# Expert choice from unscaled logits with the last batch split off, w1's scale and a square moved, first expert tile transposed by TensorE

## The chip, the cores and the metric

One core of a Trainium2 chip runs the whole kernel as one program. Its five engines (TensorE, VectorE, ScalarE, GpSimd, SyncE) have queues of their own, work through them in order, and meet at semaphores. The metric is the device time of one execution in microseconds.

## What is computed

A layer with two parts over 8 batches of 512 positions of 256 channels, 4,096 tokens in all:

```python
ah = tanh(a); y = scan(a=ah, b=b * x)             # y[t] = ah * y[t-1] + b * x[t]
x = layernorm(x + y @ w_out.T + b_out)
logits = x @ router_w.T                           # 8 experts
probs = softmax(logits); top_w, top_i = top_k(probs, 2)
comb = one_hot(top_i) weighted by top_w / sum(top_w)
h = gelu(x @ w1[e]); y_e = h @ w2[e]              # 256 -> 1024 -> 256
x = layernorm(x + sum over e of comb[:, e] * y_e)
```

## The kernel before

**First stage, batch by batch (c = 0 to 7, four tiles of 128 tokens each).** TensorE transposes x (`transpose_x`, L511) and multiplies (`project`, L521) so that one PSUM bank of `pool6` holds a tile's residual sum and, in 8 further columns, its router logits before the layer norm; six banks serve the tiles in turn. VectorE runs the recurrence (`scan`, L771), takes the statistics of each tile (`tile_stats`, L780), aggregates two tiles at a time (`aggregate`, L787), and after ScalarE's square root (`deviation`, L641) makes 1/deviation, the shift, and the two tiles' logits times 1/deviation (`scales`, L794). ScalarE then normalises the tiles into `xs` (`normalise`, L647), GpSimd splits `xs` into a high and a low half of 16 bits each (`halves`, L437), and SyncE stores both (`store_xs`, `store_xh`). Between its own steps SyncE loads the weights w1 and w2 of 8 experts, 1 MB each; the last two loads of w2 wait for the last stores, whose places they take.

**Choice and routing.** After every second batch `choose` (L805) takes eight tiles: MAX8 of each, comparisons of the logits with the two largest, ties broken by order, and two one-hot sets `oh12` and their sum `both`. After the last one, VectorE runs a scan over `both` (L854), TensorE counts ranks (L572 to L574), VectorE makes slots from them (L878 to L894), then builds four groups of one-hot tables (L905 to L908), each of which TensorE multiplies with 16 matmuls (L579) into the list of tokens by slot. VectorE makes tables of tiles per expert (L911 to L916), and from the list the index columns `idx` (L927 to L940). `gap`, the difference of the two largest logits, goes through ScalarE's exponential (L703) and makes the two weights of a token (L946 to L949), which SyncE stores as `w_rows` (L374), in runs of four.

**Weights.** Each of w1 and w2 is scaled by one power of two: ScalarE squares and sums each expert's part (`square`, L625, 16 of them), TensorE adds over partitions (`sum_squares`, L563), VectorE derives the scale (`weight_scale`, L858), ScalarE writes the high half of 16 bits (`split_high`, L695), VectorE the low half (`split_low`, L918).

**Expert stage.** Up to 39 tiles of 256 slots, 36 of which hold tokens here. For tile j GpSimd gathers the rows (`gather`, L463, two indirect DMAs) and their weights (`gather_w`, L471), SyncE transposes the gathered rows by DMA into `xgT` (`transpose_g`, L377), TensorE multiplies up (`up`, L584) and, one step later, down (`down`, L602), ScalarE applies Gelu and scales by the weight, VectorE splits Gelu's result, and GpSimd adds the rows to `xs_rows` in DRAM (`scatter`, L481). `skewed` (L42) interleaves these by step: GpSimd's order is gather(s), scatter(s-3), gather_w(s-1). GpSimd reads the number of tiles from SBUF (`tiles_used`, L314) after waiting for the first index column (L496, L497). At the end a second layer norm runs batch by batch.

Everything is ordered by hand: each engine's program is a list in which a step stands where it was written. ScalarE's list after the last batch is: square of w1's expert 7, exponential, square of w2's expert 0, high half of w1's expert 0, squares of w2's experts 1 to 7, high half of w2's expert 0, Gelu. VectorE's is: scan, gap, w1's scale, ranks and slots, one-hots, tables, low half of w1's expert 0, indices, w2's scale, weights, low half of w2's expert 0.

The banks that the change touches: `bank[0..1]` are banks of their own, `bank[2..7]` are `pool6[0..5]`.

## Time and profile before

| | us |
|---|---|
| median of 3 runs | 546.73 (546.14 to 547.59) |
| the profiled execution | 546.1 |
| its span, first to last instruction | 544.0 |
| busy: TensorE matmul | 457.2 (84%) |
| busy: GpSimd | 324.0 (60%) |
| busy: VectorE | 308.7 (57%) |
| busy: ScalarE | 242.1 (45%) |

All runs are whole executions on one core. The span leaves out some 2 us around the instructions. A busy share is a mean over stages: TensorE is busy almost without a break from 119 to 499 us, and much less ahead of that, where the other engines do the routing. "Idle before" in a row is the time that an engine stood still before an instruction, with what released it.

### The profile page before, as it was taken

What the parts mean: (1) busy time and instruction counts of PE and PEld (TensorE: products, weight loads), DVE (VectorE), ACT (ScalarE), POOL (GpSimd) and SP (SyncE); (2) the same over time, 40 slices, a digit from 0 to 9 for tenths busy, and PEclk for the clock granted to TensorE, in tenths of its full rate; (3) what the DMA queues carried; (4) which work ended last, traced back from release to release, by engine and by line L of the source; (5) the groups of instructions that cost most, each with busy time, mean ns of one, the idle gap of its engine ahead of it and who ended that gap; (6) DMA issues with size and microseconds to landing.
All of it is one profiled execution on the core that took longest, in us unless ns stands there. A gap on an engine that the chain in (4) does not pass through costs nothing.

```text
span 544.0 us, 12366 instructions
## 1 busy us (share of the span) xinstructions
PE 457.2 (84%) x3861; PEld 409.5 (75%) x3862; DVE 308.7 (57%) x650; ACT 242.1 (45%) x376; POOL 324.0 (60%) x285
## 2 busy tenths in 40 slices
PE   4998943529998998999999999999999999999100
PEld 4997942418887877888888888888888888888100
DVE  2589879918998863553454355355345435533083
ACT  3565778618665732332432333333233233332064
POOL 4045460162688887677667677667767767755333
PEclk9998985559999999999999999999999999999755
DMA  8989975063234444454354445346345444531494
GB/s 299 334 289 404 405 280 193 9 91 59 31 51 77 78 74 80 69 86 64 72 81 74 77 75 80 69 73 88 61 75 87 67 77 71 85 62 22 77 384 198
DMA packets 75033, 67.01 MB, mean 123 GB/s; under 512 B 47608, under 2 KB 65536, under 8 KB 75008
## 3 DMA queue, kind: packets, MB, share of 16 engines
q1 hardware_dynamic: 56352, 43.04, 26.0%
q0 software_dynamic: 16128, 18.93, 23.1%
q10 hardware_dynamic: 2528, 4.73, 2.4%
q8 instruction: 14, 0.23, 0.2%
q14 instruction: 11, 0.09, 0.1%
HBM read 34.91 MB, written 22.32 MB: 105 GB/s over the span
## 4 chain that ended last, share of the span: by engine, by line
PE 68%; DVE 8%; DMA 7%; ACT 5%; issue 4%; POOL 4%; SPq 1%; ACTq 1%; POOLq 0%; DVEq 0%
PE pool L617 10%; PE pool L615 10%; PE pool L616 10%; PE bank L596 5%; PE bank L597 5%; PE bank L598 5%; PE pool L596 5%; PE pool L597 5%; PE pool L598 5%; DMA arena<-xh_rows,idx 2%; PE pool L536 2%; ACT wbuf L752 2%; DMA arena<-arena 2%; PE pool L531 2%; POOL xs_rows L490 2%
## 5 line engine op out<-in xcount | busy, mean ns | idle before, releaser
L490 POOL DMA_INDIRECT xs_rows<-arena,idx x72 | 120.4, 1673 | 79.8 <-ACT arena L728 61.0
L958 DVE TENSOR_SCALAR arena<-arena,hs 128x512 f16<-128x512 f32 x144 | 70.4, 489 | 169.1 <-ACT arena L719 166.0
L615 PE MATMUL pool<-wbuf,arena 128*128 x576 | 157.0, 273 | 1.1 <-issue 1.1
L616 PE MATMUL pool<-wbuf,arena 128*128 x576 | 157.0, 273 | 0.0
L617 PE MATMUL pool<-wbuf,arena 128*128 x576 | 157.0, 273 | 0.0
L960 DVE SCALAR_TENSOR_TENSOR arena<-arena,hs 128x512 f16<-128x512 f32 x144 | 108.2, 752 | 5.1
L467 POOL DMA_INDIRECT arena<-xh_rows,idx x72 | 73.9, 1027 | 47.8 <-issue 44.7
L596 PE MATMUL bank<-arena,wbuf 128*128 128x256 f16 x288 | 79.6, 276 | 21.6 <-DMA arena<-arena 20.6
L477 POOL DMA_INDIRECT wsl<-w_rows,idx x72 | 84.0, 1167 | 22.8 <-issue 21.0
L728 ACT ACTIVATE arena<-pool,wsl 128x256 f32<-128x256 f32 x72 | 30.3, 471 | 145.6 <-PE pool L617 145.6
L597 PE MATMUL bank<-arena,wbuf 128*128 128x256 f16 x288 | 79.5, 276 | 0.0
L598 PE MATMUL bank<-arena,wbuf 128*128 128x256 f16 x288 | 79.5, 276 | 0.0
L598 PE MATMUL pool<-arena,wbuf 128*128 128x256 f16 x288 | 78.5, 273 | 0.0
L596 PE MATMUL pool<-arena,wbuf 128*128 128x256 f16 x288 | 78.5, 273 | 0.0
L597 PE MATMUL pool<-arena,wbuf 128*128 128x256 f16 x288 | 78.5, 273 | 0.0
L719 ACT ACTIVATE arena<-bank,unz 128x512 f32<-128x512 f32 x72 | 49.4, 687 | 52.4 <-PE bank L598 52.4
L719 ACT ACTIVATE arena<-pool,unz 128x512 f32<-128x512 f32 x72 | 49.5, 687 | 43.7 <-PE pool L598 43.0
L615 PEld LDWEIGHTS pool<-wbuf,arena 128*128 128x128 f16 x576 | 56.4, 98 | 7.9 <-issue 1.4
L616 PEld LDWEIGHTS pool<-wbuf,arena 128*128 128x128 f16 x576 | 56.4, 98 | 6.6
L617 PEld LDWEIGHTS pool<-wbuf,arena 128*128 128x128 f16 x576 | 56.4, 98 | 6.5
L596 PEld LDWEIGHTS bank<-arena,wbuf 128*128 x288 | 28.5, 99 | 26.6 <-issue 22.9
L920 DVE SCALAR_TENSOR_TENSOR wbuf<-wbuf,ws 128x2048 f16<-128x2048 f32 x16 | 37.0, 2345 | 2.7 <-ACT wbuf L698 2.5
(155 smaller groups left out, 591.7 us busy)
## 6 DMA issues: line engine op xcount, KB each, us to landing
wbuf<-L_ffn_w SPq DMA_DIRECT2D x16, 1024.0 KB, 8.4
arena<-L_attn_x SPq DMA_DIRECT2D x8, 512.0 KB, 4.9
xh_rows<-wbuf SPq DMA_DIRECT2D x8, 512.0 KB, 5.1
wbuf<-xs_rows ACTq DMA_DIRECT2D x8, 512.0 KB, 6.8
out<-wbuf SPq DMA_DIRECT2D x8, 512.0 KB, 2.7
xs_rows<-arena SPq DMA_DIRECT2D x4, 512.0 KB, 7.5
xs_rows<-wbuf SPq DMA_DIRECT2D x4, 512.0 KB, 7.9
arena<-xh_rows,idx POOLq DMA_INDIRECT x72, 2.8
```

What stands on the lines that cost most here:

```text
L467: nc.gpsimd.indirect_dma_start(out=xg[u][:, q, :], out_offset=None, in_=xh_rows, in_offset=column(0, j, q)).then_inc(xg_loaded[u], 16)
L477: nc.gpsimd.indirect_dma_start(out=wsl[u][:, q:q + 1], out_offset=None, in_=w_rows, in_offset=column(1, j, q)).then_inc(wsl_loaded[u], 16)
L490: nc.gpsimd.indirect_dma_start(out=xs_rows, out_offset=column(2, j, q), in_=ys[u][:, q, :], in_offset=None, compute_op=ALU.add).then_inc(y ...
L596: pe.matmul(o, w_hi, x_hi, start=(dc == 0), stop=False)
L597: pe.matmul(o, w_hi, x_lo, start=False, stop=False)
L598: last = pe.matmul(o, w_lo, x_hi, start=False, stop=(dc == DC - 1))
L615: pe.matmul(o, hh[u][:, hc, c], w_hi, start=(hc == 0), stop=False)
L616: pe.matmul(o, hh[u][:, hc, c], w_lo, start=False, stop=False)
L617: last = pe.matmul(o, hl[u][:, hc, c], w_hi, start=False, stop=(hc == HC - 1))
L719: act.activation(g[:, q, :], bank[q][:, :], ACT.Gelu, scale=unz[:, 0:1]).then_inc(gelu_done, 1)
L958: dve.tensor_scalar(hi, g[:, q, :], hs[:, 0:1], None, ALU.mult).then_inc(hh_done, 1)
L960: dve.scalar_tensor_tensor(out=lo, in0=g[:, q, :], scalar=hs[:, 0:1], in1=hi, op0=ALU.mult, op1=ALU.subtract).then_inc(h_ready, 1)
```

## The change

- `scales` no longer multiplies logits; `copy_logits` copies them from PSUM as they are, and `choose` works on the copies. 1/deviation goes into one table `rstd_all` for all tiles. `gap` is multiplied by it after the subtraction.
- `choose` takes a number of tiles. Batches 6 and 7 have a choice each: that of batch 6 stands before batch 7's statistics, that of batch 7 before the statistics of its last tile. The second half of batch 7's `scales` stands after the ranks, with `gap` behind it.
- In ScalarE's list the square of w1's expert 6 moves behind the last normalisation, the squares of w2's experts 0 to 5 ahead of w1's first high half, and those of experts 6 and 7 behind it.
- w1's scale moves on VectorE from before the ranks to behind the tables, w1's first low half from there to behind the indices, and waits until GpSimd has issued the first two gathers. TensorE forms w1's sum behind the ranks.
- GpSimd writes the table `iota_r` before batch 6's halves instead of after, and reads the number of tiles before it waits for the indices.
- The first tile's gathered rows are transposed by eight TensorE transposes into two PSUM banks, and copied to `xgT` by ScalarE, behind its last square; SyncE leaves that tile out. w2's sum stands behind these transposes on TensorE.
- VectorE waits for fewer stores and halves before the one-hot tables.

```diff
+    CH = B // 2 + 1
...
+        firstT = [bank[5 + q].bitcast(F16).rearrange("p (c t) -> p c t", c=4 * DC) for q in range(2)]
...
+        eqs = [carve(desk, at, [GT, E]) for _ in range(4)]
+        rstd_all = sb("rstd_all", [P, NT], F32)
...
             def transpose_g(j, u, half):
+                if isinstance(j, int) and j == 0:
+                    return
                 apart(sp, xg_loaded[u], 32 * (half + 1))
                 if later(j):
                     apart(sp, up_done, 4 * (j - 1))
...
+            nc.gpsimd.tensor_copy(ident16[:, :], ident[:, :])
             nc.gpsimd.tensor_copy(r_aug[:, 0, 0:P], ident[:, :])
...
-            for c in range(B - 1):
+            for c in range(B):
+                if c == B - 2:
+
+                    pool.wait_ge(xT_done, 2 * c + 2)
+                    nc.gpsimd.iota(iota_r, pattern=[[1, P], [0, NH]], base=0, channel_multiplier=0, **loose
+                                   ).then_inc(consts_made, 1)
                 halves(c)
-            pool.wait_ge(xT_done, 2 * B)
-            nc.gpsimd.iota(iota_r, pattern=[[1, P], [0, NH]], base=0, channel_multiplier=0, **loose
-                           ).then_inc(consts_made, 1)
-            halves(B - 1)
...
                     nc.gpsimd.indirect_dma_start(
                         out=xg[u][:, q, :], out_offset=None, in_=xh_rows, in_offset=column(0, j, q)
                         ).then_inc(xg_loaded[u], 16)
+                if isinstance(j, int) and j == 0:
+                    pool.sem_inc(first_out, 1)
...
             for r in range(HR):
                 pool.wait_ge(xh_stored[r], 16 * (B // HR))
+            pool.wait_ge(tables_ready, 1)
+            tiles = tiles_used(pool)
             pool.wait_ge(route_ready, 1)
-            tiles = tiles_used(pool)
             skewed(pool, NJ, [(0, gather), (3, scatter), (1, gather_w)], first=NJ - LAST, last=LAST, there=tiles)
...
             def sum_squares(m):
                 pe.wait_ge(sq_done, (m + 1) * E)
-                pe.matmul(bank[2][:, m * E:(m + 1) * E], ones32, sq[:, m, :], start=True, stop=True
+                pe.matmul(bank[4][:, m * E:(m + 1) * E], ones32, sq[:, m, :], start=True, stop=True
                           ).then_inc(sum_done, 1)
 
             pe.wait_ge(consts_made, 1)
-            sum_squares(0)
-            pe.wait_ge(both_ready, B // 2 + 1)
-            ranks = bank[3][:, 0:E * NT]
-            pe.matmul(bank[3][:, E * NT:E * NT + E], ones16[:, :], incl[:, :, NT - 1], start=True, stop=True)
+            pe.wait_ge(both_ready, CH + 1)
+            ranks = bank[1][:, 0:E * NT]
+            pe.matmul(bank[1][:, E * NT:E * NT + E], ones16[:, :], incl[:, :, NT - 1], start=True, stop=True)
             pe.matmul(ranks, from16[:, :], flat(both), start=True, stop=False)
             pe.matmul(ranks, ones16[:, :], flat(incl), start=False, stop=True).then_inc(rank_done, 1)
 
+            pe.wait_ge(norm_done, NT - 5)
+            sum_squares(0)
             for h in range(NPART):
                 pe.wait_ge(onehot_ready, h + 1)
                 for n in range(NH):
                     last = pe.matmul(bank[0][:, 0:NQ], row1h[h][:, :, n], col1h[h][:, :, n],
                                      start=(h == 0 and n == 0), stop=(h == NPART - 1 and n == NH - 1))
             last.then_inc(place_done, 1)
+
+
+            pe.wait_ge(norm_done, NT)
+            pe.wait_ge(xg_loaded[0], 32)
+            for q in range(SUB):
+                for dc in range(2 * DC):
+                    last = pe.transpose(firstT[q][:, dc, :], xg[0][:, q, dc * P:(dc + 1) * P], ident16[:, :])
+                last.then_inc(firstT_done, 1)
             sum_squares(1)
...
                 act.wait_ge(scaled, 2 * c + h + 1)
                 for i in (2 * h, 2 * h + 1):
                     act.activation(xs[c % SR][:, i, :].rearrange("p (c q) -> p c q", c=DC), res_of(FT * c + i), ACT.Identity,
-                                   bias=shift[u][:, i:i + 1], scale=rstd[u][:, i:i + 1]).then_inc(norm_done, 1)
+                                   bias=shift[u][:, i:i + 1], scale=rstd_all[:, FT * c + i:FT * c + i + 1]).then_inc(norm_done, 1)
...
                     copy_xT(c + 1)
                 if c >= 1:
                     normalise(c - 1, 1)
-                    square(0, c - 1, w1_loaded)
+                    if c < B - 1:
+                        square(0, c - 1, w1_loaded)
                 deviation(c, 0)
                 normalise(c, 0)
                 deviation(c, 1)
             normalise(B - 1, 1)
+            square(0, E - 2, w1_loaded)
...
             square(0, E - 1, w1_loaded)
             act.wait_ge(gap_done, 1)
             act.activation(gap[:, :], gap[:, :], ACT.Exp, scale=1.0 / XS).then_inc(exp_done, 1)
-            square(1, 0, w2_loaded)
+            for e in range(E - 2):
+                square(1, e, w2_loaded)
             act.wait_ge(ws_ready, 1)
             act.wait_ge(res_done, NT)
             split_high(0, 0)
-            for e in range(1, E):
+            for e in range(E - 2, E):
                 square(1, e, w2_loaded)
+            for q in range(SUB):
+                act.wait_ge(firstT_done, q + 1)
+                act.activation(xgT[0][:, :, q * P:(q + 1) * P], firstT[q][:, 0:2 * DC, :], ACT.Copy
+                               ).then_inc(xgT_ready[0], 16)
             act.wait_ge(ws_ready, 2)
             act.wait_ge(dump_ready, 16)
             split_high(1, 0)
...
+            def copy_logits(c, h):
+                t = FT * c + 2 * h
+                dve.wait_ge(res_done, t + 2)
+                dve.tensor_copy(lg[:, t:t + 2, :], pool6[:, t % RB:t % RB + 2, P:P + E]).then_inc(lg_copied, 1)
+
             def scales(c, h):
                 u, t = c % 2, slice(2 * h, 2 * h + 2)
+                r = rstd_all[:, FT * c + 2 * h:FT * c + 2 * h + 2]
                 dve.wait_ge(std_done, 2 * c + h + 1)
-                link(dve.reciprocal(rstd[u][:, t], std[u][:, t]))
-                dve.scalar_tensor_tensor(out=shift[u][:, t], in0=mv[u][:, t, 0], scalar=-1.0, in1=rstd[u][:, t],
-                                         op0=ALU.mult, op1=ALU.mult)
-                r = (FT * c + 2 * h) % RB
-                dve.tensor_tensor(lg[:, c * FT + 2 * h:c * FT + 2 * h + 2, :], pool6[:, r:r + 2, P:P + E],
-                                  rstd[u][:, t].unsqueeze(2).to_broadcast([P, 2, E]), ALU.mult
-                                  ).then_inc(scaled, 1)
-
-            def choose(t0):
-                tiles = slice(t0, t0 + GT)
-                dve.wait_ge(scaled, t0 // 2 + GT // 2)
-                for t in range(t0, t0 + GT):
+                link(dve.reciprocal(r, std[u][:, t]))
+                dve.wait_ge(lg_copied, 2 * c + h + 1)
+                dve.scalar_tensor_tensor(out=shift[u][:, t], in0=mv[u][:, t, 0], scalar=-1.0, in1=r,
+                                         op0=ALU.mult, op1=ALU.mult).then_inc(scaled, 1)
+
+            def choose(t0, n):
+
+                tiles = slice(t0, t0 + n)
+                eq1, eq2, eq1r, eq2r = (v[:, 0:n, :] for v in eqs)
+                order = rev[:, 0:n, :]
+                dve.wait_ge(lg_copied, (t0 + n) // 2)
+                for t in range(t0, t0 + n):
                     last = dve.max(mx8[:, t, :], lg[:, t, :])
                 link(last)
-                dve.tensor_tensor(eq1, lg[:, tiles, :], mx8[:, tiles, 0:1].to_broadcast([P, GT, E]), ALU.is_equal)
-                link(dve.tensor_tensor(eq2, lg[:, tiles, :], mx8[:, tiles, 1:2].to_broadcast([P, GT, E]),
+                dve.tensor_tensor(eq1, lg[:, tiles, :], mx8[:, tiles, 0:1].to_broadcast([P, n, E]), ALU.is_equal)
...
-                link(dve.tensor_tensor(eq2r, eq2, rev[:, :, :], ALU.mult))
...
-                                       k12[:, 0, :].unsqueeze(2).to_broadcast([P, GT, E]), ALU.is_equal))
...
             dve.memset(base[:, 0:1], 0.0)
             for dc in range(DC):
                 scan(0, dc)
-            for c in range(B):
-                if c + 1 < B:
-                    scan(c + 1, 0)
-                    scan(c + 1, 1)
+            for c in range(B - 1):
+                scan(c + 1, 0)
+                scan(c + 1, 1)
                 tile_stats(c, 0)
                 tile_stats(c, 1)
+                copy_logits(c, 0)
                 aggregate(c, 0)
                 tile_stats(c, 2)
                 scales(c, 0)
                 tile_stats(c, 3)
+                copy_logits(c, 1)
                 aggregate(c, 1)
                 scales(c, 1)
                 if c % 2 == 1:
-                    choose((c - 1) * FT)
-
-            dve.wait_ge(both_ready, B // 2)
+                    choose((c - 1) * FT, GT)
+
+
+            c = B - 1
+            choose((c - 1) * FT, FT)
+            tile_stats(c, 0)
+            tile_stats(c, 1)
+            copy_logits(c, 0)
+            aggregate(c, 0)
+            tile_stats(c, 2)
+            scales(c, 0)
+            copy_logits(c, 1)
+            choose(c * FT, FT)
+            dve.wait_ge(both_ready, CH)
             dve.tensor_tensor_scan(out=flat(incl), data0=flat(keep), data1=flat(both), initial=0.0,
                                    op0=ALU.mult, op1=ALU.add).then_inc(both_ready, 1)
-            dve.tensor_tensor(gap[:, :], mx8[:, :, 1], mx8[:, :, 0], ALU.subtract).then_inc(gap_done, 1)
+            tile_stats(c, 3)
+            aggregate(c, 1)
 
...
+                link(dve.tensor_reduce(t, bank[4][:, m * E:(m + 1) * E], AX.X, ALU.max))
...
-            weight_scale(0)
-            dve.tensor_scalar(unz[:, :], pow2[:, 0:1], 1.0 / (S_TOP * XS), None, ALU.mult)
-            dve.tensor_scalar(hs[:, :], ipow2[:, 0:1], S_TOP / 16, None, ALU.mult)
             dve.wait_ge(rank_done, 1)
             few = slot[:, :, 0:NT // 2]
-            cnt = bank[3][:, E * NT:E * NT + E]
-            ranks = bank[3][:, 0:E * NT].rearrange("p (e t) -> p e t", e=E)
+            cnt = bank[1][:, E * NT:E * NT + E]
+            ranks = bank[1][:, 0:E * NT].rearrange("p (e t) -> p e t", e=E)
             link(dve.tensor_tensor(few, tile_k[:, :, :], cnt.unsqueeze(2).to_broadcast([P, E, NT // 2]), ALU.is_lt))
             link(dve.tensor_reduce(nt[:, :], few, AX.X, ALU.add))
+            scales(c, 1)
+            link(dve.tensor_tensor(gap[:, :], mx8[:, :, 1], mx8[:, :, 0], ALU.subtract))
+            dve.tensor_tensor(gap[:, :], gap[:, :], rstd_all[:, :], ALU.mult).then_inc(gap_done, 1)
             link(dve.tensor_scalar(nt[:, :], nt[:, :], 1.0, None, ALU.max))
             link(dve.tensor_tensor_scan(out=base[:, 1:E], data0=one_e[:, 1:E], data1=nt[:, 0:E - 1], initial=0.0,
                                         op0=ALU.mult, op1=ALU.add))
...
             dve.wait_ge(consts_made, 2)
-            for r in range(SR):
-                dve.wait_ge(xs_stored[r], 16 * (B // SR))
-            dve.wait_ge(lo_done, B)
+            dve.wait_ge(res_done, NT)
+            dve.wait_ge(xs_stored[0], 16 * (B // SR))
+            dve.wait_ge(lo_done, B - SR + 1)
...
-            split_low(0, 0)
+            weight_scale(0)
+            dve.tensor_scalar(unz[:, :], pow2[:, 0:1], 1.0 / (S_TOP * XS), None, ALU.mult)
+            dve.tensor_scalar(hs[:, :], ipow2[:, 0:1], S_TOP / 16, None, ALU.mult)
             dve.wait_ge(place_done, 1)
             found = bank[0][:, 0:NQ]
...
             dve.tensor_tensor(idx[:, 2, :], tok[:, :], vd[:, :], ALU.add).then_inc(route_ready, 1)
 
+            dve.wait_ge(first_out, 1)
+            split_low(0, 0)
             weight_scale(1)
```

## Rows read from the trace of the kernel before

**Rows 1.** The page: chain that ended last, by engine, and median us to landing of two transfers.

```profile
PE 68%; DVE 8%; DMA 7%; ACT 5%; issue 4%; POOL 4%; SPq 1%; ACTq 1%; POOLq 0%; DVEq 0%
...
wbuf<-L_ffn_w SPq DMA_DIRECT2D x16, 1024.0 KB, 8.4
...
arena<-xh_rows,idx POOLq DMA_INDIRECT x72, 2.8
```

**Rows 2.** Chain in order of time, 60 to 160 us: start us, us, what.

```profile
82.66 0.69 DVE desk L854
...
88.76 0.82 DVE arena L905
...
100.98 2.26 DVE wbuf L920
...
104.34 0.25 DVE idx L935
...
106.34 1.20 POOL arena L467
...
107.85 5.67 DMA arena<-xh_rows,idx
...
118.65 0.39 PE bank L596
```

**Rows 3.** Timeline of VectorE, 71 to 85 us: start us, us, instruction, count.

```profile
71.71 0.75 DVE L785 BATCH_NORM_STATS2 stats<-pool 128x6 f32<-128x256 f32 x2
...
77.25 0.64 DVE L809 MAX8 desk<-desk 128x8 f32<-128x8 f32 x8
...
84.72 0.28 DVE L878 TENSOR_TENSOR desk<-tile_k,pool 128x128 f32<-128x128 f32 x1
```

**Rows 4.** Timeline of VectorE, 29 to 34 us: the first choice, its first and last operation.

```profile
30.25 0.64 DVE L809 MAX8 desk<-desk 128x8 f32<-128x8 f32 x8
...
33.00 0.84 DVE L824 TENSOR_TENSOR desk<-desk 128x64 f16<-128x64 f16 x1
```

**Rows 5.** Timeline of GpSimd, 72 to 140 us.

```profile
72.92 1.17 POOL L444 CAST wbuf<-wbuf 128x512 f16<-128x512 f32 x2 [4.66 <-ACT wbuf L654]
...
80.07 2.27 POOL L449 TENSOR_TENSOR wbuf<-wbuf 128x512 f16<-128x512 f32 x2
...
109.13 2.48 POOL L467 DMA_INDIRECT arena<-xh_rows,idx  x1 [0.30 <-issue]
...
114.00 0.94 POOL L477 DMA_INDIRECT wsl<-w_rows,idx  x1 [1.14 <-DMA w_rows<-wab]
...
139.55 2.49 POOL L490 DMA_INDIRECT xs_rows<-arena,idx  x1 [13.59 <-ACT arena L728]
```

**Rows 6.** Timeline of ScalarE, 77 to 101 us.

```profile
77.25 1.02 ACT L654 ACTIVATE wbuf<-pool,shift,rstd 128x256 f32<-128x256 f32 x2 [0.51 <-DVE desk L801]
...
80.18 1.28 ACT L703 ACT_TABLE_LOAD   x1
...
85.52 1.99 ACT L698 ACTIVATE wbuf<-wbuf,ws 128x2048 f16<-128x2048 f32 x1
...
97.90 1.92 ACT L629 ACTIVATE wbuf<-wbuf 128x2048 bf16<-128x2048 f32 x1
...
100.00 1.92 ACT L629 ACTIVATE wbuf<-wbuf 128x2048 bf16<-128x2048 f32 x1
```

**Rows 7.** Timeline of TensorE, 91 to 128 us: one-hot matmuls, second expert tile.

```profile
91.61 10.70 PE L579 MATMUL bank<-arena 128*128 128x78 f16 x64 [7.56 <-DVE arena L908]
...
127.20 0.28 PE L596 MATMUL bank<-arena,wbuf 128*128 128x256 f16 x1 [0.93 <-issue]
```

**Rows 8.** Timeline of SyncE's queue, 84 to 128 us: last loads, weights' store.

```profile
85.03 1.01 SPq L335 DMA_DIRECT2D wbuf<-L_ffn_w  x2
107.80 0.99 SPq L374 DMA_DIRECT2D w_rows<-wab  x2
```

**Rows 9.** Waits of TensorE, 150 to 500 us: in total, times, longest.

```profile
PE bank L596 <- DMA arena<-arena: 4.6, 3, 2.4
```

21 lines of the change are left out of this document (13 added, 8 removed).

## The prediction

> **What bounds the kernel now.** I began with the chain that ended last, by engine [rows 1]: most of it is TensorE, in the 36 expert tiles, and the change leaves their code alone except for the first. So the chain in order of time comes next [rows 2]. Until TensorE starts the first tile at 118.65 us, the end is set by a string of VectorE work: the choice of experts ends and a scan starts at 82.66, the one-hot tables start at 88.76, w1's low half of expert 0 stands at 100.98, the first index column is ready at 104.58 (104.34 + 0.24). Then GpSimd issues two gathers (106.34 and 107.85), the second lands 5.67 us after its issue, at 113.52, and 5.13 us more go to two DMA transposes before TensorE starts. From there the work is nearly gapless: of 350 us TensorE waits 4.6 us in three places [rows 9]. So a microsecond gained before 118.65 should be one at the end, unless the next resource is late. I read VectorE, GpSimd and ScalarE around the last batch one after the other [rows 3 to 6], then TensorE and SyncE [rows 7, 8].
>
> **The change part by part**, in times of the profiled execution (546.1 us, span 544.0; 0.6 below the median of 546.73).
>
> *Copies of the logits* replace the multiplications one for one (0.17 us each, the same shape); they stand before an aggregation, but the scale's signal comes one small operation earlier. At nothing in batches 0 to 6. The same for the additional 16-bit identity, ahead of constants that nobody waits for.
>
> *The last batch.* VectorE reached batch 7's statistics at 71.71 and the choice only at 77.25 [rows 3], with waits for deviations that ScalarE had behind a square. Now it first chooses for batch 6. A choice for eight tiles without disturbance takes 2.75 us to its last operation and some 0.25 for that, 3.0 [rows 4]; for four, between half and all of that. Four of eight MAX8 go (0.32), and nine operations lose half of 64 columns: I take 2.4. The row shows more for the disturbed one: at the last choice the same string took 5.4 us, from 77.25 to the scan at 82.66, beside GpSimd's halves, which ended at 80.07 + 2.27 = 82.34 [rows 2, 3, 5]. GpSimd's halves of batch 6 begin at 72.92, last 3.4 us and meet the new choice. So 2.4 to 4.8; I take 4.8, the like case: statistics start at 76.5.
> The Trainium skill (SBUF — State Buffer, section "SBUF: two separate sides") says that VectorE with two SBUF inputs and a GpSimd operation lock each other out of a shared pair of ports for a whole instruction. By that rule up to all of 3.4 us could be lost at each meeting of the two; the sum here goes by the rows.
>
> From 76.5: two statistics 0.75 [rows 3], copy and aggregation 0.4, ScalarE's deviation 0.3, reciprocal and shift 0.35, second logits copy 0.1 (the last four are small operations of 0.1 to 0.3 us): 1.9, to 78.4. Choice of batch 7 with GpSimd idle, since its halves now wait for a normalisation that comes later: 2.4, to 80.8. Scan 0.7: 81.5. In its place before, it ended at 83.35. The ranks then went to TensorE, and VectorE used them at 84.72, having done w1's scale meanwhile [rows 3]; without it the matmuls (about 0.7) limit: 82.25. From there to the one-hots took 4.04 (84.72 to 88.76). Added are a reciprocal, a shift and two operations of the gap: 0.6. GpSimd's halves of batch 7 now fall beside this stretch: 0 to 3.4, I take 1.0 as half of that stretch reads PSUM or one input. One-hots start at 82.25 + 5.65 = 87.9, against 88.76.
>
> *w1's scale and low half behind the tables.* Four one-hot groups take 10.8; after the last, TensorE needs 16 of its 64 matmuls, a quarter of 10.7 = 2.7 [rows 7], beside which the tables (1.4) and w1's scale (1.4) fit. Then 1.4 to the first index column (from 103.17, the end of the low half, to 104.58). 87.9 + 10.8 + 2.7 + 1.4 = 102.8, against 104.58: the low half's 2.3 no longer stands there.
>
> *First gathers.* The register load, moved ahead of the wait, leaves of the 1.76 us between index and gather some 0.3 (bounds 0.1 and 1.1). Gathers at 103.1 and 104.4. The median gather lands after 2.8 us [rows 1]; this one took 5.67, and its rival in time was the store of the weights, issued at 107.80 with pieces of 16 bytes [rows 8], seen landed by 114.00 [rows 5]. That store now comes 5 us or more after the gathers, and VectorE's low half waits for them too: beside it the third gather took 2.48 us [rows 5]. Bounds 2.8 and 5.67, I take 2.8: landed at 107.2.
>
> *TensorE's transposes.* No row shows a 16-bit transpose; the nearest are the one-hot matmuls, 10.7 / 64 = 0.17 each. Eight: 1.3; the first four done at 107.9, all by 108.5 (bounds: half and twice that). The Trainium skill (TensorE: Matmul & The Clock Gate, "Part 4: PE-mode transpose") gives about 390 ns for one in isolation; by that eight would take 3.1 us and the sum 0.9 more.
>
> *ScalarE.* From the scaled signal at 82.25 + 0.6 + 0.35 = 83.2: normalise two tiles 1.1; then ten squares (two of w1, eight of w2), 2.10 each as from 97.90 to 100.00: 21.0; table load and exponential 1.5; high half 1.9 [rows 6]. It is free at 108.7, later than the first four transposes. Two copies of 512 columns: 256 cost 0.51, so 0.5 to 1.0 each, I take 0.65. Done at 110.0. TensorE starts the first tile at 110.2: **8.4 us earlier**. ScalarE sets it, 1 us ahead of the gather's path. The last loads of w2 wait for the last store of batch 7; they were issued at 85.03 [rows 8], and GpSimd's last halves, 82.34 before, now end near 88.5: issue at 91.5. The median of these loads lands after 8.4 us [rows 1], so at 100; their squares come at 104.5. Covered by 4.5.
>
> *What is late next.* The second tile started 8.55 after the first, when all four Gelus were done: 118.75. w2's scale, waiting for the tenth square (about 109.0), then weights: 0.6 + 2.7, so the store's issue at 112.3 to 113.3, and SyncE keeps order: the DMA transposes of tile 1 stand behind. 5.13 from there: 118.4, in time by 0.3, if the store's small packets don't hold them; if they do, the 6.2 us from its issue to 114.00 are spent first: 118.5 + 3.6 = 122.1. GpSimd has the same store before the third tile's gather: 118.5 + four issues (4.7) + 2.8 − 1 + 5.1 = 130.1, against 129.3 wanted. I count 0.5 for both. After that the shift is kept: GpSimd's first scatter waited 13.59 us for ScalarE [rows 5], so the queue isn't bound there.
>
> Sum: −8.4 + 0.5 = −7.9; 546.1 − 7.9 = **538.2 us**.
>
> **Rivals.**
> *The store of the weights holds the second tile* (queue order on SyncE). For it: the store is issued only 5 to 6 us before that tile is due, before 10.9 us ahead of the first. Against: no gather runs beside the store any more, so it may land sooner than after 6.2. Price 3.4: 541.6. Chance 0.17.
> *The first gather stays slow*: 5.67 belongs to it and not to the store. Landed at 110.1, transposed 111.4, copied 112.1: first tile at 112.3, 540.3. Chance 0.13.
> *No collision of VectorE and GpSimd*: the new choice takes 2.4, the scaled signal moves to 80.8 and with it ScalarE's string and the gather's: 535.8. Chance 0.12; rows 3 and 5 speak against it.
> *Slower: w2's last loads.* The tenth square precedes the copies in ScalarE's order, so all waits if the loads are late. The load begins only when the last halves are stored. It decides once the loads land after 104.5 and turns the sign once they land after 112.5: 21 us from their issue at 91.5, against a median of 8.4. With 25 us: 550. Chance 0.04.
> *Nothing gained*: the 8 us are given back where TensorE follows GpSimd's gathers (three waits, 4.6 us, between 150 and 500). Against: these waits count from the first scatter, which moves along. 546. Chance 0.04.
>
> **How the numbers follow.** Forecast 0.50 (own range 536.5 to 540), the others as above. About 0.3% (1.6 us) is what a measurement can tell. Faster 0.50 + 0.17 + 0.13 + 0.12 = 0.92, same 0.04, slower 0.04. Range 535.3 to 541.8: from just below the no-collision case (535.8, by the lower bound of the copies) to just above the held second tile (541.6); no gain, slower, and combinations of the bounds beyond either end are left out, some 2 in 10.
>
> **What would show it.** First up-projection matmul at 110 (109 to 111.5), released by ScalarE's copy and not by a DMA; one-hots starting near 88; first index near 103; a first gather that lands in under 3 us; ten squares without a gap until 108.7; the second tile 8.5 after the first. Wrong: a first matmul later than 113, w2's loads seen as the releaser of a square, a wait of over 1 us before the second or third tile, or waits of over 7 us in the rest of the expert stage.

## The result, and the profile after

The changed kernel takes 540.05 us (median of 4 runs, 539.14 to 540.52), beside 546.93 for the kernel before in the same comparison: a ratio of 0.9862, with a 95% interval of 0.9837 to 0.9888, or 7.5 us (6.1 to 8.9) of 546.93. The forecast was 538.2, its range 535.3 to 541.8. The profiled execution took 539.75 us, with a span of 537.9. One execution among all that follow, of e2_halves3, took 1705.73 us for a reason that its record doesn't show, and is left out of the figures.

The total is near. The steps that make it up are not, and the rows show it. First the chain that ended last, by engine, on the page of the changed kernel:

```profile
PE 65%; DVE 10%; ACT 7%; DMA 6%; issue 6%; POOL 5%; ACTq 1%; SPq 0%; POOLq 0%; DVEq 0%
```

It looks like that of [rows 1]. The timeline of VectorE in the changed kernel (start us, us, instruction, count) tells more:

```profile
61.43 1.26 DVE L806 TENSOR_TENSOR_SCAN arena<-th,bank 128x512 f32<-128x512 f32 x1
...
67.74 0.37 DVE L845 MAX8 desk<-desk 128x8 f32<-128x8 f32 x4
...
72.43 0.75 DVE L815 BATCH_NORM_STATS2 stats<-pool 128x6 f32<-128x256 f32 x2
...
74.30 0.37 DVE L845 MAX8 desk<-desk 128x8 f32<-128x8 f32 x4
...
76.82 0.69 DVE L902 TENSOR_TENSOR_SCAN desk<-keep,desk 128x256 f16<-128x256 f32 x1
...
78.31 0.29 DVE L924 TENSOR_TENSOR desk<-tile_k,bank 128x128 f32<-128x128 f32 x1 [0.20 <-PE bank L587]
...
80.45 1.99 DVE L935 TENSOR_TENSOR desk<-desk 128x256 f32<-128x256 f16 x2
...
83.65 1.04 DVE L942 CAST slr<-slr_i 128x64 f16<-128x64 int32 x1
...
84.83 0.81 DVE L955 TENSOR_TENSOR arena<-arena,slj 128x1248 f16<-128x1248 f16 x1
...
99.56 0.24 DVE L987 SCALAR_TENSOR_TENSOR idx<-va,vn 128x78 uint32<-128x78 f32 x1
100.42 2.35 DVE L970 SCALAR_TENSOR_TENSOR wbuf<-wbuf,ws 128x2048 f16<-128x2048 f32 x1
```

The last batch's work, which began with its statistics at 71.71 [rows 3], now begins with batch 6's choice at 67.74. That choice took 4.69 us (67.74 to 72.43), and from there to the one-hot tables it is 12.40 more, at 84.83. So from the start of this stretch to the one-hots it is 17.09 us, against 88.76 − 71.71 = 17.05 before [rows 2, 3]. The one-hots start 3.93 us earlier, and every bit of it was there before this stretch began. The first index column stands at 99.80, 14.97 after the one-hots, instead of at 104.58.

TensorE's expert tiles (the value in brackets is its idle time, and what ended it):

```profile
105.52 1.01 PE L603 MATMUL pool<-ident,arena 128*128 128x128 f16 x8 [7.18 <-DMA arena<-xh_rows,idx]
...
107.58 0.39 PE L619 MATMUL bank<-arena,wbuf 128*128 128x256 f16 x1 [0.71 <-ACT arena L738]
...
118.22 0.28 PE L619 MATMUL bank<-arena,wbuf 128*128 128x256 f16 x1 [3.26 <-DMA arena<-arena]
...
131.59 0.28 PE L619 MATMUL bank<-arena,wbuf 128*128 128x256 f16 x1 [1.05 <-DMA arena<-arena]
```

The first tile starts at 107.58 instead of 118.65: 11.07 us earlier. The second, at 118.22 instead of 127.20 [rows 7], is 8.98 earlier, and the third only 6.10 (131.59 against 137.69). At the end 6.35 are left (546.1 − 539.75, the two profiled executions). Five of eleven microseconds are given back by the third tile. The chain in order of time, 100 to 120 us, shows the first of two givers:

```profile
101.61 3.77 DMA arena<-xh_rows,idx
...
109.41 0.37 SPq L381
...
109.82 7.65 DMA w_rows<-wab
...
117.73 0.30 POOL wsl L490
```

The store of the weights is issued at 109.41 and lands at 117.47. On SyncE the DMA transposes of the second tile stand behind it, and on GpSimd the gather of the weights stands in front of the third tile's rows. GpSimd's timeline of the changed kernel shows what that does:

```profile
117.73 3.04 POOL L490 DMA_INDIRECT wsl<-w_rows,idx  x1 [11.61 <-DMA w_rows<-wab]
...
123.34 0.94 POOL L478 DMA_INDIRECT arena<-xh_rows,idx  x1 [0.30 <-issue]
...
133.69 1.64 POOL L503 DMA_INDIRECT xs_rows<-arena,idx  x1 [0.30 <-issue]
```

The wait of 1.14 us [rows 5] has grown to 11.61, and that of 13.59 before the first scatter is gone. From 117.73 on GpSimd issues one indirect DMA behind the other, with no idle time above 0.31 us before the next, until the one at 176.79: it has become the bound of the early expert stage.

The second giver is the clock. In these windows (us from start to end; width; busy us and instructions of TensorE's matmuls, its weight loads, VectorE, ScalarE and GpSimd; granted clock; DMA share; GB/s) TensorE stands still from 114.96 to 118.22, and then runs for most of four microseconds near the lower of its two levels (1.2 GHz, a granted clock of 0.5), with half as many matmuls in a window as afterwards:

```profile
116.00:118.00 2.00, 0.00 (x0) 0.00 (x0) 1.72 (x4) 2.00 (x2) 0.27 (x1) 1.00 0.04 4
118.00:120.00 2.00, 1.78 (x10) 1.33 (x11) 2.00 (x2) 1.47 (x1) 2.00 (x1) 0.62 0.00 0
120.00:122.00 2.00, 2.00 (x12) 1.43 (x11) 2.00 (x1) 0.69 (x1) 1.70 (x2) 0.53 0.01 0
122.00:124.00 2.00, 2.00 (x21) 1.80 (x19) 1.90 (x5) 0.69 (x1) 1.70 (x2) 1.00 0.01 0
```

From the second to the third tile it took 13.37 us, against 10.49 before. Of the 2.9 us, 1.05 are the wait before the third tile, and the rest is of the size of the slow clock: the two windows hold 10 and 12 matmuls, the next one alone 21. The same comes once more, before the sixth tile:

```profile
166.04 0.28 PE L619 MATMUL bank<-arena,wbuf 128*128 128x256 f16 x1 [2.69 <-DMA arena<-arena]
```

```profile
166.00:168.00 2.00, 1.96 (x11) 1.43 (x12) 0.00 (x0) 0.00 (x0) 1.39 (x3) 0.57 0.01 0
```

From 168 to 170 it is 12 matmuls at 0.58. So each of these two waits costs nearly 2 us of clock beside itself.

### The profile page after: what moved, and what is told of

Its sections match the earlier page's. It is cut to its first block, busy times and chain, and to the rows that moved or that the text cites. A ratio compares the mean times of both kernels' runs of the same rounds, so it can differ in the third digit from the quotient of the medians.

```text
span 537.9 us, 12415 instructions
## 1 busy us (share of the span) xinstructions
PE 459.3 (85%) x3869; PEld 410.5 (76%) x3870; DVE 310.0 (58%) x661; ACT 243.9 (45%) x378; POOL 328.9 (61%) x286
## 4 chain that ended last, share of the span: by engine, by line
PE 65%; DVE 10%; ACT 7%; DMA 6%; issue 6%; POOL 5%; ACTq 1%; SPq 0%; POOLq 0%; DVEq 0%
PE pool L638 10%; PE pool L639 10%; PE pool L640 10%; PE bank L619 5%; PE bank L621 5%; PE bank L620 5%; PE pool L621 5%; PE pool L620 5%; PE pool L619 5%; ACT wbuf L782 2%; POOL wsl L490 2%; POOL arena L478 2%; DMA w_rows<-wab 1%; POOL xs_rows L503 1%; DMA arena<-xh_rows,idx 1%
## 5 line engine op out<-in xcount | busy, mean ns | idle before, releaser
L503 POOL DMA_INDIRECT xs_rows<-arena,idx x72 | 117.5, 1632 | 67.5 <-ACT arena L758 48.5
L490 POOL DMA_INDIRECT wsl<-w_rows,idx x72 | 85.1, 1181 | 33.2 <-issue 21.3
L478 POOL DMA_INDIRECT arena<-xh_rows,idx x72 | 79.9, 1109 | 37.1 <-issue 21.6
L619 PE MATMUL bank<-arena,wbuf 128*128 128x256 f16 x288 | 81.1, 282 | 7.7 <-DMA arena<-arena 7.0
L621 PE MATMUL bank<-arena,wbuf 128*128 128x256 f16 x288 | 81.1, 282 | 0.0
L620 PE MATMUL bank<-arena,wbuf 128*128 128x256 f16 x288 | 80.9, 281 | 0.0
## 6 DMA issues: line engine op xcount, KB each, us to landing
wbuf<-L_ffn_w SPq DMA_DIRECT2D x16, 1024.0 KB, 10.5
xs_rows<-arena SPq DMA_DIRECT2D x4, 512.0 KB, 11.3
```

What stands on the lines that cost most here:

```text
L478: nc.gpsimd.indirect_dma_start(out=xg[u][:, q, :], out_offset=None, in_=xh_rows, in_offset=column(0, j, q)).then_inc(xg_loaded[u], 16)
L490: nc.gpsimd.indirect_dma_start(out=wsl[u][:, q:q + 1], out_offset=None, in_=w_rows, in_offset=column(1, j, q)).then_inc(wsl_loaded[u], 16)
L503: nc.gpsimd.indirect_dma_start(out=xs_rows, out_offset=column(2, j, q), in_=ys[u][:, q, :], in_offset=None, compute_op=ALU.add).then_inc(y ...
L619: pe.matmul(o, w_hi, x_hi, start=(dc == 0), stop=False)
L620: pe.matmul(o, w_hi, x_lo, start=False, stop=False)
L621: last = pe.matmul(o, w_lo, x_hi, start=False, stop=(dc == DC - 1))
```

## The experiments

Twelve kernels ran, in three comparisons, each with its own runs of the kernel before (medians 546.52, 545.61 and 546.3). Ratios are to those, in brackets their 95% intervals; kernels of different comparisons are set side by side by their ratios.

**Unscaled logits alone (e1_unscaled).** The kernel before with only this part of the change:

```diff
-                dve.tensor_tensor(lg[:, c * FT + 2 * h:...], pool6[:, r:r + 2, P:P + E],
-                                  rstd[u][:, t]..., ALU.mult).then_inc(scaled, 1)
+            def copy_logits(c, h):
+                dve.wait_ge(res_done, t + 2)
+                dve.tensor_copy(lg[:, t:t + 2, :], pool6[:, ...]).then_inc(lg_copied, 1)
...
+            dve.tensor_tensor(gap[:, :], gap[:, :], rstd_all[:, :], ALU.mult).then_inc(gap_done, 1)
```

> The kernel before with the unscaled logits alone: copies instead of multiplications, the table of 1/deviation, the gap multiplied afterwards; order, choices of eight tiles and all else as before. Theory 1 (the first stage's 3.9 us of the changed kernel come from here: the choice starts some 0.2 us sooner after each second batch, and the choice after batch 3 then ends before GpSimd's halves begin, 3.2 instead of 5.15 us): the scan of batch 7 starts near 61.5 to 62.5 instead of 65.89, the one-hot tables near 85 instead of 88.76, the total 3 to 4.5 us shorter, near 543. Theory 2 (they come from GpSimd's table moved ahead of batch 6's halves or from the splitting of the last batch): the scan of batch 7 within 0.5 us of 65.89, total within 1 us of before.

Measured: 540.18 us, ratio 0.9868 [0.9841, 0.9894]. This one part is worth as much as the whole change. The choice stands where I expected it, and the total is lower than expected: the one-hots start at 84.20 and the first tile at 114.39, 4.6 and 4.3 us earlier than before, and the profiled execution, the slowest of the four, took 542.18, 3.9 less. The medians are 6.3 apart; the rows don't show where the other two come from. The choice after batch 3 in the kernel before, on VectorE and on GpSimd, whose halves of 16 bits run beside it:

```profile
45.34 0.65 DVE L809 MAX8 desk<-desk 128x8 f32<-128x8 f32 x8
...
48.50 0.96 DVE L822 TENSOR_TENSOR desk<-rev,k 128x64 f16<-128x64 f32 x1
49.49 1.28 DVE L824 TENSOR_TENSOR desk<-desk 128x64 f16<-128x64 f16 x1
```

```profile
46.97 1.17 POOL L444 CAST wbuf<-wbuf 128x512 f16<-128x512 f32 x2 [2.40 <-ACT wbuf L654]
48.22 2.27 POOL L449 TENSOR_TENSOR wbuf<-wbuf 128x512 f16<-128x512 f32 x2
```

And the same in e1_unscaled, VectorE, then GpSimd:

```profile
44.09 0.64 DVE L814 MAX8 desk<-desk 128x8 f32<-128x8 f32 x8
...
46.57 0.23 DVE L827 TENSOR_TENSOR desk<-rev,k 128x64 f16<-128x64 f32 x1
...
47.27 2.37 DVE L778 TENSOR_TENSOR_SCAN arena<-th,bank 128x512 f32<-128x512 f32 x2
```

```profile
46.62 1.21 POOL L446 CAST wbuf<-wbuf 128x512 f16<-128x512 f32 x2 [3.03 <-ACT wbuf L656]
```

The choice comes 1.25 us earlier, GpSimd's halves only 0.35. They wait for a normalisation that stands behind this operation of ScalarE, and that one now waits for TensorE:

```profile
44.38 1.26 ACT L640 ACTIVATE arena<-bank,ab 128x512 f32<-128x512 f32 x2 [0.60 <-PE bank L519]
```

Before, the last two operations of the choice ran beside GpSimd's subtraction and took 0.96 and 1.28 us; the choice took 5.15, from 45.34 to the next scan at 50.49. In e1_unscaled the first of the two takes 0.23 us, and the choice 3.18. In the changed kernel it is 3.19. The ledger of VectorE from the scan of batch 2 to the scan of batch 7, where the changed kernel is 65.89 − 61.43 = 4.46 us ahead: 0.58 are there at batch 2's scan (24.42 against 23.84), 0.40, 1.96 and 0.57 come at the three choices of eight tiles, and 0.95 in the five stretches between, each 0.1 to 0.3 shorter (of the 4.46, 0.49 are lost again before batch 6's choice). The first 0.58 belong to the execution and not to the edit: e2_halves3, without the edit, has this scan at 23.89.

**Only the collision in the choice of batch 3 taken away (e2_halves3).** The kernel before, with GpSimd's halves of batch 3 held back until that choice is made:

```diff
             for c in range(B - 1):
+                if c == 3:
+                    pool.wait_ge(both_ready, 2)
                 halves(c)
```

> The kernel before with one wait more: GpSimd holds the halves of batch 3 until the choice after batch 3 is made; nothing else differs. Theory 1 (collision of the two engines is what makes that choice 5.15 us long): the choice takes 3.0 to 3.3 us, the scan that followed at 50.49 starts near 48.4 to 48.7, and the total is 1.5 to 2 us shorter. Rival (the choice's last operations are slow for another reason, their 16-bit rows for instance, or the time is given back by halves that are now 2 us late for their buffers): the choice stays over 4.5 us, or the scan of batch 7 stays at 65.9.

Measured: 542.36 us (four executions), 0.9917 [0.9883, 0.995]. VectorE, then GpSimd:

```profile
44.79 0.65 DVE L811 MAX8 desk<-desk 128x8 f32<-128x8 f32 x8
...
47.55 0.44 DVE L826 TENSOR_TENSOR desk<-desk 128x64 f16<-128x64 f16 x1
47.69 2.37 DVE L778 TENSOR_TENSOR_SCAN arena<-th,bank 128x512 f32<-128x512 f32 x2
```

```profile
48.05 1.17 POOL L444 CAST wbuf<-wbuf 128x512 f16<-128x512 f32 x2 [4.04 <-DVE desk L826]
```

The choice takes 2.90 us without GpSimd beside it, and the one-hots start at 85.41 instead of 88.76. Of these 3.35 us, 0.53 were there at batch 2's scan, before the edit could act, 2.25 come from this choice, and 0.57 from the one after batch 5, which took 2.89 instead of 3.46. One wait on another engine, in one batch, gives about two thirds of what e1 gives (4.2 of 6.3 us, with wide intervals), and more than the 1.5 to 2 that I had expected. The Trainium skill (SBUF — State Buffer, section "SBUF: two separate sides") says that VectorE with two SBUF inputs and a GpSimd operation that reads SBUF exclude each other from a shared pair of ports for a whole instruction; the last operation here, 1.28 us beside the subtraction and 0.44 without it, agrees.

**SyncE's order (e3_sp_order).** The changed kernel, with the second tile's DMA transposes ahead of the store of the weights:

```diff
             sp.wait_ge(route_ready, 1)
+            transpose_g(1, 1, 0, True)
+            sp.wait_ge(wab_ready, 1)
+            ... the store of w_rows, moved here ...
             skewed(sp, NJ, [(0, transpose_g)], last=LAST, there=tiles_used(sp))
```

> The changed kernel with SyncE's DMA transposes of the second tile ahead of its store of the weights. Theory 1 (the second tile waited 3.26 us because its transposes stood behind the store in SyncE's queue): the second tile starts at 115.9 to 116.2 instead of 118.22, at the full clock. But the third tile's gather stands on GpSimd behind the gather of weights, which waits for the same store, so the third tile still starts at 131.5 to 133, with a wait of 4 to 6 us before it, and the total stays within 1 us of 539.75 or is up to 1.5 longer. Rival (the second tile's start is what all later tiles follow): the third tile starts 2 to 4 us earlier, near 128, and the total is 2 to 4 us shorter than that of the changed kernel. If the transposes were slow in themselves, the second tile stays near 118.

Measured: 539.56 us, 0.987 [0.9844, 0.9896]: nothing at the end. The second tile started at 115.05 without a wait for a DMA, 3.2 us earlier than in the changed kernel, and the third at 129.56, after a longer wait:

```profile
129.56 0.28 PE L619 MATMUL bank<-arena,wbuf 128*128 128x256 f16 x1 [3.85 <-DMA arena<-arena]
```

TensorE's waits for DMA transposes between 100 and 500 us (in total, times, longest) say the same, first for the changed kernel, then for e3_sp_order:

```profile
PE bank L619 <- DMA arena<-arena: 7.0, 3, 3.3
```

```profile
PE bank L619 <- DMA arena<-arena: 8.1, 4, 3.9
```

**Both orders (e4_both_orders), and GpSimd's alone (e5_pool_order).** GpSimd gathers the third tile's rows before the first tile's weights; e4 has SyncE's order of e3 as well:

```diff
-            skewed(pool, NJ, [(0, gather), (3, scatter), (1, gather_w)], ...)
+            skewed(pool, NJ, [(0, gather), (2, gather_w), (3, scatter)], ...)
```

> The changed kernel with both orders changed: SyncE transposes the second tile ahead of the store of the weights, and GpSimd issues in each step the rows' gather, then the weights' gather of the tile two steps back, then the scatter, so that the third tile's gather no longer waits for the store. Theory 1: second tile at 116, third tile at 126.5 without a wait, total 4 to 5 us shorter than the changed kernel's 539.75, near 535. Rival (GpSimd's queue as a whole bounds the first ten tiles, so what is gained there is waited for later): third tile at 126.5 but later waits of TensorE on DMA transposes grow from 2.7 to 6 us and more, total within 1.5 us of the changed kernel.

> The changed kernel with GpSimd's order alone changed (rows' gather, weights' gather of the tile two steps back, scatter); SyncE keeps the store of the weights ahead of the second tile's transposes. Theory 1 (GpSimd's queue stood behind the store, and SyncE's queue too, and these are two losses): the second tile still starts at 118 after a wait of 3 us at the lower clock, the third at 130 to 131 with no or a short wait, and the later waits on DMA transposes (2.7 us) are gone, since they are gone with both orders changed. Total 535 to 537. Rival (GpSimd's order does nothing without SyncE's): total within 1 us of 540. Second rival (GpSimd's order is all of it): total below 531.

Measured: 529.13 us, 0.9678 [0.9654, 0.9702], for both; 530.81 us, 0.9722 [0.9683, 0.9762], for GpSimd's alone. I had expected near 535 and 535 to 537; the second fits its second rival, that GpSimd's order is all of it. With both, TensorE waited for no DMA transpose after the first tile. The profiled execution of e4_both_orders took 528.42, 11.3 less than that of the changed kernel: the waits of 7.0, twice nearly 2 for the clock, and 0.8 by which the first tile was earlier (106.80) are about that. With GpSimd's alone the second tile's wait for the store is left, and it is the only one:

```profile
PE bank L619 <- DMA arena<-arena: 2.4, 1, 2.4
```

In e5_pool_order GpSimd issued the third tile's gathers at 106.09 and 107.33, and stood before the first scatter for 4.33 us. GpSimd's order is what holds the changed kernel, for some 8 us (0.9862 to 0.9722). SyncE's is worth some 2 on top (0.9678), which the two intervals don't tell from nothing, and nothing without it.

**The low half of w1 after the gathers have landed (e6_low_after_landing).** e4 with

```diff
-            dve.wait_ge(first_out, 1)
+            dve.wait_ge(xg_loaded[0], 32)
             split_low(0, 0)
```

> Both orders changed as in the run of that name, and VectorE's first low half waits for the landing of the first two gathers instead of the signal behind their issue. Theory 1 (the signal fires ahead of the second gather, so that the low half starts at 100.42, before that gather at 101.61, and makes it 2.0 instead of 1.0 us long): the second gather takes 0.95 to 1.0 us, the rows land 1 us sooner, the first tile starts at 105.9 to 106.3 instead of 106.8, held by the low half; total 0.5 to 1 us below 529.1. Rival (the second gather is long in itself): it stays at 2.0 us, the low half comes 5 us later and the first tile at 107.5 or later.

Measured: 528.27 us, 0.9681 [0.9639, 0.9724]: not to be told from e4. GpSimd's first gathers, in the changed kernel and then in e6_low_after_landing:

```profile
100.11 1.20 POOL L478 DMA_INDIRECT arena<-xh_rows,idx  x1 [15.48 <-DVE idx L987]
101.61 2.01 POOL L478 DMA_INDIRECT arena<-xh_rows,idx  x1 [0.30 <-issue]
```

```profile
99.26 1.20 POOL L478 DMA_INDIRECT arena<-xh_rows,idx  x1 [15.73 <-DVE idx L987]
100.76 0.98 POOL L478 DMA_INDIRECT arena<-xh_rows,idx  x1 [0.30 <-issue]
```

The collision is real: the second gather's issue takes 2.01 us beside the low half (100.42 to 102.77) and 0.98 without it, so the rows are there a microsecond sooner. Beside e4_both_orders TensorE's transposes start at 103.62 instead of 104.78 and the first tile at 106.01 instead of 106.80, after a wait of 1.0 us for the low half itself:

```profile
PE bank L619 <- DVE wbuf L970: 1.0, 1, 1.0
```

**The first tile by DMA transposes (e7_dma_transposes).** The changed kernel, the first tile transposed by SyncE's DMAs as before:

```diff
-                if isinstance(j, int) and j == 0:
-                    return
...
-            ... TensorE's eight transposes, ScalarE's two copies ...
```

> The changed kernel with the first tile's transposes given back to SyncE's DMA, behind the store of the weights as before; TensorE's transposes and ScalarE's copies are left out, all else is as in the changed kernel. Theory 1 (the first tile's lead of 11 us is mostly lost at the second tile, so TensorE's transposes are worth little at the end): first tile at 113 to 115.5 instead of 107.6, second tile at 122 to 124, third at 132 to 134, total 541 to 543, that is 1 to 3 us above the changed kernel. Rival (the first tile's start carries through to the end): total 6 us or more above, at 546.

Measured: 538.97 us, 0.9865 [0.9828, 0.9902]. I had expected it slower, and it wasn't. The first tile started at 113.48, 5.9 us later than in the changed kernel; the second at 121.93, without the wait for the store, 3.7 later; the third at 132.41, 0.8 later; and at the next wait the two are level (165.91 and 166.04). The waits for DMA transposes:

```profile
PE bank L611 <- DMA arena<-arena: 13.4, 4, 8.9
```

Of these, 8.9 are the wait before the first tile and 4.5 the three later ones, which are 7.0 in the changed kernel. What TensorE's transposes win at the first tile is gone by the sixth, which fits GpSimd's queue as the pace of both.

**The last batch not split (e8_last_not_split).** The changed kernel with one choice of eight tiles after batch 7, as before:

```diff
-            for c in range(B - 1):
+            for c in range(B):
...
                 if c % 2 == 1:
                     choose((c - 1) * FT, GT)
...
-            choose((c - 1) * FT, FT)
...
-            choose(c * FT, FT)
```

> The changed kernel with the last batch as before: one choice for eight tiles after batch 7's statistics and scales, the ranks behind it. Theory 1 (splitting the last batch gave nothing, since its first choice meets GpSimd's halves of batch 6 and the slots then meet those of batch 7; the kernel of before with unscaled logits alone reached the one-hots at 84.20, the changed one at 84.83): the one-hots start within 0.7 us of 84.8 and the total is within 1.5 us of the changed kernel's. Rival (the split is worth 1.5 us or more): one-hots at 86.3 or later.

Measured: 535.86 us (533.58 to 539.05), 0.9824 [0.9767, 0.988]. VectorE's first one-hot operation:

```profile
83.95 0.81 DVE L944 TENSOR_TENSOR arena<-arena,slj 128x1248 f16<-128x1248 f16 x1
```

That is 0.88 us earlier than with the split. The choice of eight tiles again met GpSimd's halves (5.12 us), but the pair of operations on the slots took 1.12, where the changed kernel has 1.99. The totals' intervals overlap. VectorE's stretch from batch 7's scan to the one-hots says more: 22.16 us here (61.79 to 83.95) and 23.40 in the changed kernel (61.43 to 84.83). In the six kernels with the split it is 22.9 to 23.4, in the five with unscaled logits and no split (e1, e8, e10, e11, e12) 21.6 to 22.7. So on VectorE the split gained nothing and lost about 1 us.

**GpSimd's order in the kernel before (e9_before_pool_order), and with unscaled logits (e10_unscaled_pool_order).** The edit of e5, made to the kernel before and to e1.

> The kernel before with GpSimd's order alone changed: rows' gather, weights' gather of the tile two steps back, scatter. Theory 1 (TensorE's later waits on DMA transposes, 4.6 us in three places, come from the rows' gather standing last in GpSimd's cycle): these waits are gone, first and second tile start as before (118 and 127, within the 0.5 us by which the first stage differs from run to run), total 4 to 5 us below before, ratio 0.991 to 0.993. Rival (the waits vanished only because the expert stage began earlier or SyncE's order helped): waits of 3 us or more remain, total within 1.5 us of before.

> The kernel before with two parts: unscaled logits and GpSimd's order; choice of eight tiles, w1's scale, low half, register load, DMA transposes as before. Theory 1: the parts add, 6.3 us and 4.3 us, so a ratio near 0.980 to 0.982, some 535.5 us; the routing parts of the change are worth nothing until the orders let them through, and then 5 us more (530.8 with GpSimd's order alone changed in the changed kernel). Rival (the routing parts are worth nothing even then): ratio at or below 0.973, the same as that run.

Measured: 540.04 us, 0.9887 [0.9853, 0.9922]; and 534.3 us, 0.9787 [0.9747, 0.9826]. TensorE's waits for DMA transposes from 100 to 500 us, in the kernel before and in e9_before_pool_order:

```profile
PE bank L596 <- DMA arena<-arena: 20.6, 4, 16.0
```

```profile
PE bank L596 <- DMA arena<-arena: 15.1, 1, 15.1
```

Only the wait for the first tile is left. The three later waits (4.6 us, [rows 9]) are gone, and the first tile came 1.0 earlier (117.64): 5.6 of the 6.3 us of the medians, within the interval. The two parts add: 6.3 for the logits, 6.3 for the order, 12.0 together. e5_pool_order has the rest of the change as well and is at 0.9722 where e10_unscaled_pool_order is at 0.9787: with GpSimd's order mended the routing parts and the transposes give some 3.5 us, though the intervals overlap a little, and without it nothing.

**Combined (e11_combined), and the same with DMA transposes (e12_combined_dma).** e6 with the last batch not split; and that with the first tile transposed by SyncE, ahead of the second tile's and of the store:

```diff
             sp.wait_ge(route_ready, 1)
+            transpose_g(0, 0, 0, True)
             transpose_g(1, 1, 0, True)
```

> Both orders changed, low half behind the landing, and the last batch not split. Theory 1: one-hots 0.9 us earlier than with the split (83.95 against 84.83 in the changed kernel), nothing else moves, so the total is 0.5 to 1 us below the run with the split (528.3), ratio 0.965 to 0.968. Rival (the earlier one-hots are met by ScalarE, whose squares then end no sooner, or the difference was from run to run): within 0.3 us of it.

> The combined kernel with the first tile's transposes given to SyncE's DMA, ahead of the second tile's and of the store of the weights; TensorE's transposes and ScalarE's copies are left out. Theory 1 (TensorE's transposes gave nothing in the changed kernel, 540.05 against 538.97, only because the second and third tile waited for the store): first tile near 108.5 instead of 105, second and third 3 to 4 us later too, total 2.5 to 4 us above the combined kernel. Rival (the transposes by TensorE are worth nothing in any order): within 0.7 us of it.

Measured: 527.36 us (526.83 to 528.73), 0.9657 [0.9627, 0.9688]; and 527.62 us, 0.9663 [0.9632, 0.9694]. e11_combined is the fastest kernel of the study, 19 us below the kernel before and about 2% below the changed one (0.9657 / 0.9862). The chain of e12_combined_dma in order of time shows why TensorE's transposes are worth so little even here:

```profile
99.59 2.80 DMA arena<-xh_rows,idx
102.47 1.31 SPq L385
103.83 2.59 DMA arena<-arena
...
106.67 0.39 PE bank L614
```

From landing (102.39) to the first tile it is 4.3 us with nothing ahead of them in the queue. In e11_combined eight transposes start at 102.07 and the first tile at 104.46, 1.0 of it a wait for the low half. The first tile is 2.2 us earlier and the second 1.4 (113.71 against 115.10), and of this 0.3 arrives at the end (medians; the intervals overlap). The theory that gave TensorE's transposes 2.5 to 4 us once the orders are mended fell. I didn't follow where the last microsecond goes.

## Why the prediction came out

The total lies in the range partly by luck. The first tile came 2.6 us earlier than forecast, and 4.7 us were lost behind it where 0.5 were counted; the two errors nearly cancel. By its steps, in the order of the prediction:

- **"Copies of the logits … At nothing in batches 0 to 6."** This failed, by nearly 4 us. The last batch's work began 3.97 us earlier (0.58 from the execution, 2.93 at the three choices, 0.95 between them, less the 0.49). I priced the operation (0.17 for 0.17) and not its place. Once the logits need no deviation, their copies stand where VectorE waited anyway, each choice has one operation less ahead of it, and in batch 3 it is nearly over when GpSimd's halves begin. I had seen that collision, in the last choice of [rows 3, 5], and took it for a matter of the last batch alone. e1 shows that this part gives the whole gain, and e2 that the collision in one batch is about two thirds of it.
- **The last batch.** The choice of batch 6 was right (4.8 foreseen, 4.69), as were the statistics (1.9, 1.87) and the second choice (2.4, 2.52). The stretch from the ranks to the one-hots was short by 0.9 (5.65 foreseen, 78.31 to 84.83 = 6.52): GpSimd's halves of batch 7 ran from 80.44 to 84.6 and met the slots, which is the term "I take 1.0" at nearer to 2. So the split moved the collision from the choice to the slots and gained nothing (17.09 against 17.05; e8).
- **Index and gathers.** From one-hots to index 14.97 against 14.9. The gather landed after 3.77, where I had taken 2.8: the second one's issue took 2.01, since VectorE's low half had already begun (e6). "VectorE's low half waits for them too" isn't so: it started at 100.42, and the second gather at 101.61. The rival with the slow gather at 5.67 fell.
- **Transposes and ScalarE.** 1.01 for eight, where 1.3 was foreseen. The Trainium skill's figure (TensorE: Matmul & The Clock Gate, "Part 4: PE-mode transpose") is about 390 ns for one transpose in isolation. One record here is 0.27 to 0.31 us long, but the eight overlap, so eight times the figure, 3.1 us, isn't what this trace shows. ScalarE was free at 104.29 and then idle for 1.92: with the scaled signal 3.9 earlier its string no longer set the first tile, and the gather did. Its length was right (25.5 foreseen, 24.97). Against the forecast, the index was 3.0 early (99.80 for 102.8), the landing 1.8 (105.39 for 107.2), and the first tile 2.6 (107.58 for 110.2), as ScalarE no longer stood ahead of it: 11.07 gained instead of 8.4.
- **"What is late next … I count 0.5 for both."** This failed by 4.5 at the third tile (4.97 for 0.5), more than the 2.6 by which the first was early. From the store's issue to the gather that waited for it 8.3 us passed (109.41 to 117.73), where I had 6.2, and it did hold the DMA transposes of the second tile: 3.26 us of wait, as in the rival at 0.17, priced there at 3.4. On top of that came the slow clock, and the third tile.
- **"After that the shift is kept … so the queue isn't bound there."** This was the wrong reading of a row. The 13.59 us before the first scatter are spare time, and spare time is used up by whatever moves its two ends together. The first tile moved forward by 11, and the weights' gather, behind the store, moved back from 114.00 to 117.73. What was left was nothing, and such a queue doesn't catch up: its six issues for one tile took 11.8 us (from 128.46 to 140.25, gather to gather), and TensorE's tile 10.5 (from 142.24 to 152.72). So it fell further behind, until TensorE waited again, 2.69 us at 166.04. e5 and e4 take this away and gain 8 and 10 us by the ratios. e3, which takes the second tile's wait away and leaves GpSimd's order, gains nothing.

Of the signs that I gave, the first tile was released by ScalarE's copy and the ten squares ran without a gap, as foreseen; its time (107.58, outside 109 to 111.5), the one-hots, the index, the first gather and the distance of the second tile (10.64 for 8.5) were off; and the sign against the forecast, "a wait of over 1 us before the second or third tile", came true at both. By its mechanism, then, the case is nearest to the rival "The store of the weights holds the second tile", from a first tile 2.6 us earlier than that rival had. What the change's own moves gave alone follows from e1: at the end, with GpSimd's order as it was, nothing that can be measured beyond the unscaled logits.

Still open: why 8.3 us pass here from the store's issue to the gather that waits for it, and 6.2 before; how the gain of e1 divides between the collisions and the shorter batches, and what makes the two microseconds that its rows don't show; and why e8's runs are spread over 5.5 us. A collision also comes and goes with less than the change moves: e9_before_pool_order, whose first stage is that of the kernel before, began batch 2's scan 1.80 us earlier (22.62), but its choice after batch 5 met GpSimd's halves and took 5.15 us instead of 3.46, so that it came to batch 7's scan at 65.77, as before. A version in which SyncE's store is written in larger pieces wasn't tried.

## What to carry to other kernels

When an edit lets a step begin a little earlier, look at what it ran beside in every round and not only in the one that the change is about: about 0.2 us less ahead of each choice, added up, took 2 us off one of them, because it got out of another engine's way. Time that an engine spends waiting is spare only against the present start of everything around it; before crediting a shift to the end, subtract the shift from each wait in every in-order queue, and see which goes through zero. In such a queue a step that waits for a late result (the weights) should stand behind those that don't need it (the next rows): that one line was worth 6 us to the kernel before and 8 to the changed one, about as much as the whole change.

## What the runs showed of the hardware that I had not expected

- An increment that GpSimd's list has behind two indirect gathers arrived before the second was processed: VectorE, waiting for it, started at 100.42, and the second gather's record starts at 101.61. Waiting for the landing instead (e6) removed the overlap.
- A gather's issue on GpSimd takes 0.98 us alone and 2.01 beside VectorE's two-input operation of 2.35 us. The Trainium skill (SBUF — State Buffer, "SBUF: two separate sides") describes GpSimd being kept from writing its descriptors while VectorE, in a fast copy, holds the shared ports; this pair of rows, with another operation on VectorE, looks the same.
- Small operations lose most for their size. A cast of 64 columns on VectorE took 1.04 us at 83.65 beside GpSimd's subtraction, and 0.21 in e11_combined, where GpSimd stood idle; a pair of 256 columns took 1.99 instead of 1.12.
- The store of 16-byte pieces takes 7.65 us to land. The DMA transposes issued behind it at 111.38, which share no data with it, let TensorE start at 118.22, 6.8 us later; in e12_combined_dma, with nothing ahead, it was 4.2 (102.47 to 106.67).
- After a wait of 3.26 us TensorE's granted clock was 0.62 and 0.53 in the next two windows of 2 us, and back at 1.00 in the one after; after 2.69 us it was 0.57 and 0.58, and in e8_last_not_split after 2.31 us 0.53 and 0.62. In e3_sp_order it stayed at 1.00 after a wait of 3.85 us (129.56). So the length of the wait alone doesn't say whether the clock falls.
